# Attention's value products in f16 parts, with exponentials evaluated twice and subtracted in PSUM

## What was changed

Each unit's exponential is evaluated twice by ScalarE from the same scores: once rounded to f16 into `probs`, once in f32 back into the PSUM bank. VectorE subtracts the first from the second and writes the f16 rest. The bank is free for the next scores after that subtraction. The values are brought to f32 in `v32`, and split into f16 parts by ScalarE and VectorE once per turn. A numerator is then 3 part products of 2 heads of each of 4 units, a denominator 2. `probs` has eight slots of two f16 parts, of the size of eight f32 slots.

```diff
-    PRING = 9
+    PRING = 8
...
-        vs = sb("vs", [P, 2, 2 * NP2, 4 * DH])
+        v32 = sb("v32", [P, 2, D])
+        vs = sb("vs", [P, 2, 2 * NP2, 4 * DH], F16)
...
-        probs = sb("probs", [P, PRING, 2, LQ])
+        p32 = sb("p32", [P, 2, T])
+        probs = sb("probs", [P, 2, PRING, 2, LQ], F16)
...
-                scores[first + u * (HC - first) // STU].append([("st", u), ("ex", u)])
+                scores[first + u * (HC - first) // STU].append([("st", u), ("ex", u), ("pl", u)])
...
+            add("v_split", at=1)
             add("stk", "stq", at=1)
...
+            def values_hi(j, u):
+                due(act, d_v, j, 1, 1)
+                due(act, pe_pv, j - 1, 4, 4)
+                for b in range(2):
+                    act.activation(vs[0:NK, 0, b * NP2:(b + 1) * NP2, :].rearrange("k g (a c) -> k g a c", a=4)[:, :, 0:4:3, :],
+                                   v32[0:NK, b, :].rearrange("k (g a c) -> k g a c", a=2, c=DH), ACT.Copy).then_inc(a_vh, 1)
...
             def exps(j, u):
+                scores = SB[u % 2][0:NK, :]
                 due(act, pe_st, j, STU, u + 1)
                 if u < PRING:
-                    due(act, pe_pv, j - 1, 4, (STU + u - PRING) // 4 + 1)
+                    due(act, pe_pv, j - 1, 4, 4)
                 else:
                     due(act, pe_pv, j, 4, (u - PRING) // 4 + 1)
-                act.activation(probs[0:NK, slot(j, u), :, :], SB[u % 2][0:NK, :].rearrange("k (h t) -> k h t", h=2), ACT.Exp,
-                               scale=DH ** -0.5).then_inc(a_ex, 1)
+                act.activation(probs[0:NK, 0, u % PRING, :, :], scores.rearrange("k (h t) -> k h t", h=2), ACT.Exp,
+                               scale=DH ** -0.5).then_inc(a_ph, 1)
+                act.activation(scores, scores, ACT.Exp, scale=DH ** -0.5).then_inc(a_ex, 1)
...
+                nc.vector.scalar_tensor_tensor(v32[0:NK, :, :], DN[0:NK, :].rearrange("k (b f) -> k b f", b=2), 1 / SW,
+                                               bv_bc[0:NK, :].unsqueeze(1).to_broadcast([NK, 2, D]), ALU.mult, ALU.add)\
+                         .then_inc(d_v, 1)
...
+            def values_lo(j, u):
+                due(dve, a_vh, j, 2, 2)
+                for b in range(2):
+                    own = [vs[0:NK, part, b * NP2:(b + 1) * NP2, :].rearrange("k g (a c) -> k g a c", a=4)[:, :, 0:4:3, :]
+                           for part in range(2)]
+                    nc.vector.tensor_tensor(own[1], v32[0:NK, b, :].rearrange("k (g a c) -> k g a c", a=2, c=DH), own[0],
+                                            ALU.subtract).then_inc(d_vl, 1)
...
+            def p_lo(j, u):
+                due(dve, a_ex, j, STU, u + 1)
+                nc.vector.tensor_tensor(probs[0:NK, 1, u % PRING, :, :], SB[u % 2][0:NK, :].rearrange("k (h t) -> k h t", h=2),
+                                        probs[0:NK, 0, u % PRING, :, :], ALU.subtract).then_inc(d_pl, 1)
...
                 if u >= 2:
-                    due(pe, a_ex, j, STU, u - 1)
+                    due(pe, d_pl, j, STU, u - 1)
...
-                due(pe, a_ex, j, STU, 4 * g + 4)
-                for bank, stat in ((num, vs), (den, None)):
-                    for e in range(2):
+                due(pe, d_pl, j, STU, 4 * g + 4)
+                num_ops = [(e, vs[0:NK, a, b * NP2:(b + 1) * NP2, e * QD:(e + 1) * QD], c) for e in range(2) for a, c in PARTS]
+                den_ops = [(e, None, c) for e in range(2) for c in range(2)]
+                for bank, ops in ((num, num_ops), (den, den_ops)):
+                    for n, (e, stat, c) in enumerate(ops):
                         for r in range(4):
...
+                            mm = nc.tensor.matmul(bank[QD * r:QD * r + QD, :],
+                                                  ones2[0:NK, e, :] if stat is None else stat[:, 4 * t + r, :],
+                                                  probs[0:NK, c, (4 * g + r) % PRING, e, :],
+                                                  start=n == 0, stop=n == len(ops) - 1)
                 mm.then_inc(pe_pv, 1)
```

More of the change, by code:

```diff
@@ L91, in program @@
         ident = sb("ident", [P, P])
-        ones2 = sb("ones2", [P, 2, QD])
+        ones2 = sb("ones2", [P, 2, QD], F16)
         neghalf = sb("neghalf", [P, 8])
@@ L161, in program @@
         acc = sb("acc", [P, 2, D])
-        probs_f = probs[:, :, :, :].rearrange("p u h t -> p (u h t)")
+        probs_f = probs[:, :, :, :, :].rearrange("p a u h t -> p (a u h t)").bitcast(F32)
         st_ev = probs_f[:, 0:KD * HR].rearrange("p (k c) -> p k c", k=KD)
@@ L186, in program @@
         eb2rep2 = e32[:, :, :].rearrange("p k n -> p (k n)")[:, 0:E * P].rearrange("p (e c) -> p e c", e=E)
-        st_sq = qst[:, :, :].rearrange("p a t -> p (a t)").bitcast(F32)[:, 0:2 * KD * D].rearrange("p (k c) -> p k c", k=KD)
+        st_sq = p32[:, 0:KD, :]
         st_sk = nx[:, :, :, :].rearrange("p a k t -> p (a k t)").bitcast(F32).rearrange("p (k c) -> p k c", k=KD)
@@ L208, in program @@
         neg_ok, neg_in = sem("neg_ok"), sem("neg_in")
-        bv_ok = sem("bv_ok")
         (x_in, c_in, ab_in, qst_in, kst_in, mst_in, out_done) = (
@@ L216, in program @@
                                             "rt", "vw", "h", "l2"))
-        (a_xn, a_xq, a_xqh, a_kv, a_kvh, a_cth, a_k, a_kh, a_g, a_qh, a_mt, a_ex, a_ao, a_nx, a_nxh, a_e2, a_wh,
+        (a_xn, a_xq, a_xqh, a_kv, a_kvh, a_cth, a_k, a_kh, a_vh, a_g, a_qh, a_mt, a_ph, a_ex, a_ao, a_nx, a_nxh, a_e2, a_wh,
          a_rex, a_vw, a_th, a_hh, a_gth, a_base, a_xk) = (
-            sem("a_" + n) for n in ("xn", "xq", "xqh", "kv", "kvh", "cth", "k", "kh", "g", "qh", "mt", "ex", "ao",
+            sem("a_" + n) for n in ("xn", "xq", "xqh", "kv", "kvh", "cth", "k", "kh", "vh", "g", "qh", "mt", "ph", "ex", "ao",
                                     "nx", "nxh", "e2", "wh", "rex", "vw", "th", "hh", "gth", "base", "xk"))
-        (d_par, d_st, d_mv, d_kvl, d_ctl, d_kl, d_v, d_q, d_gl, d_ql, d_mx, d_rd, d_ao, d_aol, d_x1,
+        (d_par, d_st, d_mv, d_kvl, d_ctl, d_kl, d_v, d_q, d_vl, d_gl, d_ql, d_mx, d_pl, d_rd, d_ao, d_aol, d_x1,
          d_st2, d_mv2, d_xn2, d_nxl, d_nm, d_nms, d_rl, d_ei, d_w, d_wl, d_lg, d_pr, d_vw, d_h, d_gp, d_acc, d_un, d_rs) = (
-            sem("d_" + n) for n in ("par", "st", "mv", "kvl", "ctl", "kl", "v", "q", "gl", "ql", "mx",
+            sem("d_" + n) for n in ("par", "st", "mv", "kvl", "ctl", "kl", "v", "q", "vl", "gl", "ql", "mx", "pl",
                                     "rd", "ao", "aol", "x1", "st2", "mv2", "xn2", "nxl", "nm", "nms", "rl", "ei", "w",
@@ L233, in program @@
         FIRST = [("power", 0), ("norm", 0), ("norm", 1), "split_ab", "trc", "tr1", "mod_c", "mod_c_lo", ("mod_x", 0), ("mod_x", 1), "x_hi", "x_lo",
-                 "kv", "kv_hi", "kv_lo", ("q", 0), ("q", 1), ("q_ev", 0), ("q_ev", 1), "q_hi", "q_lo", "stk", "stq", "split_n", "res", "ctr", "ct_hi", "ct_lo",
+                 "kv", "kv_hi", "kv_lo", ("q", 0), ("q", 1), ("q_ev", 0), ("q_ev", 1), "q_hi", "q_lo", "stk", "stq", "split_n", "res", "v_split", "ctr", "ct_hi", "ct_lo",
                  "g", "g_hi", "g_lo"]
@@ L327, in last_order @@
             return order
-        def slot(j, u):
-            return (j * STU + u) % PRING
         def following(j):
@@ L731, in gate @@
                 act.activation(gp[:, :], gp[:, :], ACT.Tanh, scale=0.5).then_inc(a_gth, 1)
-            all_turns(act, {"norm": normalise, "split_n": split_hidden, "load": load, "mod_x": modulate_x, "x_hi": x_hi, "mod_c": modulate_c, "kv_hi": kv, "ct_hi": keys_hi,
+            all_turns(act, {"norm": normalise, "split_n": split_hidden, "load": load, "mod_x": modulate_x, "x_hi": x_hi, "mod_c": modulate_c, "kv_hi": kv, "v_split": values_hi, "ct_hi": keys_hi,
                             "g_hi": fold_keys, "q_hi": q_hi, "mt_hi": maxima, "ex": exps, "ao_hi": normed_hi, "vw_hi": vw_hi,
@@ L746, in _ @@
             dve.wait_ge(setup_ev, 5)
-            nc.vector.memset(ones2[:, 0, 0:DH], SW).then_inc(setup_ev, 1)
-            nc.vector.memset(ones2[:, 1, DH:QD], SW).then_inc(setup_ev, 1)
+            nc.vector.memset(ones2[:, 0, 0:DH], 1.0).then_inc(setup_ev, 1)
+            nc.vector.memset(ones2[:, 1, DH:QD], 1.0).then_inc(setup_ev, 1)
             dve.wait_ge(const_ok, 2)
@@ L831, in _ @@
             dve.wait_ge(setup_ev, MEMSETS + len(units))
-            nc.vector.tensor_scalar(bv_bc[:, :], bv_bc[:, :], SW, None, ALU.mult).then_inc(bv_ok, 1)
             def split_ab(j, u):
@@ L859, in kv @@
                 due(dve, pe_v, j, 1, 1)
[L860 to L866, removed]
+                due(dve, d_vl, j - 1, 2, 2)
+                nc.vector.scalar_tensor_tensor(v32[0:NK, :, :], DN[0:NK, :].rearrange("k (b f) -> k b f", b=2), 1 / SW,
+                                               bv_bc[0:NK, :].unsqueeze(1).to_broadcast([NK, 2, D]), ALU.mult, ALU.add)\
+                         .then_inc(d_v, 1)
                 due(dve, a_kh, j, 1, 1)
```

(20 more changed lines are left out.)

## The computation

```python
q = (xq @ Wq + bq).reshape(B, Lq, nh, dh)          # B 32, Lq 256, nh 16, dh 16
kv = (xkv @ Wkv + bkv).reshape(B, Lkv, 2, nh, dh)  # Lkv 120
k, v = kv[:, :, 0], kv[:, :, 1]
scores = jnp.einsum('bqhd,bkhd->bhqk', q, k) / jnp.sqrt(jnp.float32(dh))
attn = jax.nn.softmax(scores, axis=-1)
out = jnp.einsum('bhqk,bkhd->bqhd', attn, v).reshape(B, Lq, H)
x = x_q + (out @ Wp + bp)
...
```

## Baseline

| | before |
|---|---|
| measured, median of 3 | 1616.98 us |
| the profiled execution's own time | 1615.25 us |
| its span in the profile | 1613.4 us |
| granted TensorE clock, mean share of full | 0.973 |
| TensorE matmuls busy (PE) | 1449.4 us, 90% |
| VectorE busy (DVE) | 1052.0 us, 65% |
| ScalarE busy (ACT) | 812.6 us, 50% |
| GpSimd busy (POOL) | 442.3 us, 27% |
| chain that ended last | issue 31%, PE 30%, DVE 17%, ACT 11%, POOL 5%, DMA 4% |

### Its profile

How to read it: one execution, slowest core, us unless ns; L and a number is a source line. 1 busy time by engine, 2 the same in 40 slices (tenths; PEclk the granted TensorE clock), 3 DMA queues, 4 the chain that set the end, 5 groups by cost and what they waited for, 6 DMA issues and landing times.

```text
span 1613.4 us, 30483 instructions
## 1 busy us (share of the span) xinstructions
PE 1449.4 (90%) x11642; PEld 1006.2 (62%) x11642; DVE 1052.0 (65%) x2147; ACT 812.6 (50%) x1656; POOL 442.3 (27%) x426
## 2 busy tenths in 40 slices
PE   5848799999999999899999999998999999999997
PEld 3525557575666657576666757576675757566565
DVE  4445557576675857677676757676675757667464
ACT  1325463746455473745556373645547374554442
POOL 1010232324132332423132231414233242313132
PEclk9858899999999999999999999999999999999998
DMA  8120102011110102011110201111010201110000
GB/s 254 56 48 11 42 9 59 4 30 36 30 34 12 55 7 53 12 31 37 23 40 10 57 4 31 36 30 33 14 53 8 59 4 30 36 25 19 5 15 14
DMA packets 70066, 55.16 MB, mean 34 GB/s; under 512 B 27456, under 2 KB 66688, under 8 KB 69920
## 3 DMA queue, kind: packets, MB, share of 16 engines
q1 hardware_dynamic: 52640, 38.81, 9.4%
q10 hardware_dynamic: 17280, 14.40, 3.2%
HBM read 23.84 MB, written 8.62 MB: 20 GB/s over the span
## 4 chain that ended last, share of the span: by engine, by line
issue 31%; PE 30%; DVE 17%; ACT 11%; POOL 5%; DMA 4%; SPq 0%; ACTq 0%; POOLq 0%; DVEq 0%
PE H L1033 8%; PE S L1033 5%; DVE h L999 4%; DVE mx L893 4%; DMA xin<-in_x 4%; PE M L1033 3%; PE O L1033 3%; PE S L1185 3%; DVE acc L1015 2%; POOL hs L514 2%; ACT xn L591 2%; PE O L1202 2%; PE DN L1202 2%; POOL x1k L519 2%; PE DN L1033 2%
## 5 line engine op out<-in xcount | busy, mean ns | idle before, releaser
L514 POOL TENSOR_TENSOR hs<-h,hs 128x512 f16<-128x512 f32 x224 | 258.4, 1156 | 475.5 <-ACT hs L722 475.5
L1033 PE MATMUL H<-nx,w_n 128*128 128x512 f16 x1344 | 328.4, 380 | 31.2 <-DVE h L999 31.0
L999 DVE SCALAR_TENSOR_TENSOR h<-h,H 128x512 f32<-128x512 f32 x224 | 153.1, 683 | 208.7 <-ACT h L716 208.5
L1033 PEld LDWEIGHTS H<-nx,w_n 128*128 128x128 f16 x1344 | 124.2, 98 | 156.6 <-DVE h L999 46.0
L722 ACT ACTIVATE hs<-h 128x512 f16<-128x512 f32 x224 | 140.8, 629 | 133.1 <-DVE h L999 133.1
L1033 PE MATMUL H<-wt,vw 121*128 121x256 f16 x1344 | 183.8, 272 | 0.0
L662 ACT ACTIVATE probs<-S 120x512 f32<-120x512 f32 x256 | 145.7, 598 | 58.6 <-PE S L1185 58.4
L1033 PEld LDWEIGHTS H<-wt,vw 121*128 121x128 f16 x1344 | 130.8, 97 | 64.1
L716 ACT ACTIVATE h<-H 128x512 f32<-128x512 f32 x224 | 131.1, 585 | 69.4 <-PE H L1033 69.4
L1033 PE MATMUL S<-w_ev,ct 128*120 128x512 f16 (+1 forms) x768 | 160.6, 355 | 1.8
L893 DVE TENSOR_REDUCE mx<-S 128x4 f32<-128x480 f32 x256 | 154.8, 646 | 11.2 <-PE S L1163 10.8
(11 more groups left out here) (256 smaller groups left out, 2163.3 us busy)
## 6 DMA issues: line engine op xcount, KB each, us to landing
qst<-feat SPq DMA_DIRECT2D x192, 64.0 KB, 2.0
xin<-in_x ACTq DMA_DIRECT2D x16, 512.0 KB, 4.3
out<-x1k SPq DMA_DIRECT2D x16, 512.0 KB, 2.9
kst<-kvx SPq DMA_DIRECT2D x384, 15.0 KB, 1.8
cin<-in_ctx ACTq DMA_DIRECT2D x16, 240.0 KB, 4.8
probs<-in_L_xcond_e_w SPq DMA_DIRECT2D x6, 512.0 KB, 8.8
hs<-in_L_xcond_e_w SPq DMA_DIRECT2D x4, 512.0 KB, 10.5
qst<-mth SPq DMA_DIRECT2D x16, 128.0 KB, 3.0
```

The source lines that it names most:

```text
L514: nc.gpsimd.tensor_tensor(hs[:, 1, m, :], h32[:, m % 2, :], hs[:, 0, m, :], ALU.subtract).then_inc(g_hl, 1)
L999: nc.vector.scalar_tensor_tensor(h32[:, m % 2, :], h32[:, m % 2, :], 1.0, HB[m % 2][:, :], ALU.add, ALU.mult)\
L1033: mm = nc.tensor.matmul(bank, lhsT, rhs, start=first and n == 0, stop=last and n == len(pairs) - 1)
```

## Measured

The kernel now needs 6.0% more time.

The changed kernel takes 1714.37 us (median of 4 runs, 1703.94 to 1718.62) against 1616.88 us before, a ratio of 1.0597 with a 95% interval of 1.0544 to 1.0649: 97.5 us slower. The profiled execution of the changed kernel is its slowest run, 1718.62 us, with a span of 1716.8 us and a mean granted clock of 0.950 (before: 0.973).

A forecast was written before the change was run, and what follows sets the result against it. No single engine was taken to bind the kernel before, ScalarE after: 26.6 us plus 2.5 us of gaps makes 29.1 us, 5.1 us more, less some 0.6 us. Sixteen turns at 4.5 us are 72 us: 1690 us, range 1640 to 1740.

The forecast's parts named there:

- No single engine binds the kernel before: In the 24 us stretch of a turn with nearly all exponentials: TensorE busy 22.5 us, ScalarE 17.0, VectorE 12.4; none binds.
- Slower, 1690 us in a range of 1640 to 1740: Whole kernel: predicted 1690 us, range 1640 to 1740; chances: slower 0.83, the same 0.04, faster 0.13.
- The value products get cheaper by 0.5 to 1.0 us a group: TensorE's value products: from 2.1 us to 1.1 to 1.6 us a group in f16, 2 to 4 us less a turn.
- ScalarE becomes the limit: Stretch with the exponentials: ScalarE needs 17.0 + 9.6 = 26.6 us, TensorE about 19.5 us, so faster value products there are hidden.
- The hold of the bank: Score banks: two exponentials and the subtraction hold one for 1.8 us in place of 0.6 us before TensorE may write again.
- 2.5 us of gaps on ScalarE: Stretch with the exponentials: 2.5 us allowed for tanh and cast waiting for hidden products, estimated from 7 us idle before.
- The second exponential at 598 ns: ScalarE, each of 16 units: one more exponential of 598 ns, adding 9.6 us a turn.
- The subtraction at 618 ns: VectorE, each of 16 units: a subtraction out of PSUM like the one of 618 ns, adding 9.9 us a turn.
- The stretch grows by 5.1 us a turn, less 0.6 us given back behind it: Stretch with the exponentials: 29.1 us, 5.1 us more; the fourth value product behind it gives back some 0.6 us.
- All sixteen turns alike: All turns: the same loss of 4.5 us was taken for each of the sixteen, 72 us together.
- The way to the other side: ScalarE's work spreads into idle time around the stretch, TensorE stays the limit: about 3 us a turn gained; faster: 0.13.

## Looking back

### Why the prediction was right in its direction and short in its size

The main cause: each of the two score banks stayed occupied through two exponentials and a subtraction on another engine, 1.8 us at the least in place of 0.6 us. TensorE, which writes the next scores only then and keeps the following hidden chunk behind them in its order, stood still: 101.6 us in front of the score products in place of 28.0 us. With the same exponentials, subtractions and products, but the bank handed back after the second exponential, the kernel took 1653.5 us in place of 1714.4 us. By the ratios to the kernel before (1.0252 and 1.0597) that is 56 of the 97 us. Part of the 56 us is a lower TensorE clock that came with the waits; with the clock held full and the bank held as long as ever the ratio was 1.0515, so some 40 us are not the clock's. With the bank handed back early, 41 us of loss are left; ScalarE, with its second exponentials, is then busy for 21.45 of the 22.31 us in which the exponentials run.

- **No single engine binds the kernel before.** This failed. With the cheaper products alone, one exponential and no subtraction, the kernel took 1575.3 us against 1615.0 us before: 39.7 us less, nearly all of the 42.8 us of value products that TensorE was spared there. So TensorE's work did set the time there.
- **Slower, 1690 us in a range of 1640 to 1740.** Measured 1714.4 us. The direction and the range held, the middle was 24 us short.
- **The value products get cheaper by 0.5 to 1.0 us a group.** They went from 2.1 to 1.54 us on the mean (1.45 us at full clock), within what was said. That this saving would be hidden behind the longer stretch fits TensorE's longer waits, but no run has the additions with the dearer products, so it isn't shown.
- **"ScalarE becomes the limit", at 26.6 us a turn: its 17.0 us of before and 16 second exponentials of 0.598 us.** This step failed. The 24 us window behind the 17.0 us reaches 3 us past the exponentials and holds 2.4 us of other ScalarE work there; for the stretch with the exponentials alone the forecast is 14.6 + 9.6 = 24.2 us. With two exponentials and no subtraction ScalarE was the limit, busy for 21.6 of 21.8 us to the end of the last unit's first exponential, and the kernel took 1638.2 us; the changed kernel needs 24.8 us there with ScalarE 90% busy (22.28 of 24.83 us). With one exponential and the subtraction, ScalarE's work is nearly that of before, and the kernel still took 1645.6 us. Over the kernel with the cheaper products alone (0.9753 of the time before) the second exponential alone added 3.95 points, the subtraction alone 4.39, and both together 8.44. In turns at full clock the stretch grew from 18.88 us by 2.92, 3.59 and 5.95 us: nearly the sum, 6.51 us. So they lie for the most part one behind the other on one path; that the points add up whole owes something to the clock, which was below full in 3, none and 11 of the 14 middle turns. The hold of the bank was named, 1.8 us in place of 0.6 us, but then only ScalarE's sum was priced.
- **2.5 us of gaps on ScalarE.** They came out at 2.55 us (24.83 - 22.28), by luck: they were put down to the tanh and the cast that wait for hidden products. Without the subtraction, with the same tanh and cast, ScalarE idled for 0.2 us only.
- **The second exponential at 598 ns.** Mis-sized. A row's duration is not what one more costs: ScalarE was busy 7.7 us more in the stretch (22.28 - 14.58), 0.51 us for each of the 15 second exponentials in it, as neighbours overlap. The Trainium skill, in ScalarE: Activation LUTs, section "What ACT_TABLE_LOAD costs", says that back-to-back ACTIVATEs overlap by about 93 ns. The trace agrees: the chain shows the second for 0.50 us of its 599 ns.
- **The subtraction at 618 ns.** Mis-sized too: the row it was read from is a mean over two shapes (683 ns at 120x512, 423 ns at 120x259). It took 687 ns, 11.0 us a turn of VectorE in place of 9.9 us.
- **The stretch grows by 5.1 us a turn, less 0.6 us given back behind it.** At full clock it grew by 4.4 us (20.9 to 25.3 us with the last second exponential), less than forecast; but turn to turn the kernel lost 5.96 us (91.84 to 97.80). The lower clock added 1.8 us on the mean of the 14 middle turns, and behind the stretch only 0.2 us came back.
- **TensorE's clock was left out.** In 11 of 14 middle turns the granted clock fell below full after TensorE had waited again and again for a bank, and the stretch was up to 3.1 us longer: a hidden product's six 512-column matmuls took 2.75 us in place of 1.46 us. With 320 matmuls put into those waits the clock stayed full in all 14 and the time fell to 1698.1 us. By the ratios the clock cost some 13 us net of what the filling itself costs (2 to 24 us by the intervals); the sum of the excess over 24.83 us in the profiled run is 25 us.
- **All sixteen turns alike.** They weren't: the first turn has no hidden chunks between its units, and its stretch went from 14.59 to 24.38 us, 9.8 us in one turn. Some 1.4 us of that is the clock: with the waits filled it was full there, and the stretch took 22.97 us.
- **The way to the other side, 1570 us, with TensorE still the limit.** That is what the products do alone (1575.3 us), not what they do with the second exponential and the subtraction.

The clock, row by row in one turn of the changed kernel (TensorE's timeline: start, us, what, idle before and who ended it):

```profile
818.11 0.43 PE L1200 MATMUL S<-qst,kst 112*120 112x256 f16 x2 [1.30 <-DVE probs L908]
...
820.44 0.68 PE L1200 MATMUL S<-qst,kst 112*120 112x256 f16 x2 [0.70 <-DVE probs L908]
820.91 2.75 PE L1048 MATMUL H<-nx,w_n 128*128 128x512 f16 x6
...
833.42 1.46 PE L1048 MATMUL H<-nx,w_n 128*128 128x512 f16 x6
```

The pair of score products that ended the second wait took 0.68 us in place of 0.43, and the hidden product behind it 2.75 us: the lower of TensorE's two levels, 1.2 in place of 2.4 GHz. The Trainium skill, in TensorE: Matmul & The Clock Gate, section "What's actually happening", says that the lower level is the default and that activity releases it; the trace agrees, as the same kernel with these waits filled stayed at the upper level.

### What to carry to other kernels

When a step is added between two engines that share a small ring of banks, price the hold of a bank from the write to the moment it may be written again, not only the busy time of the busiest engine; several engines at 75 to 90% can together be the limit. Moving the last reader off the bank (here to SBUF, at the same work) bought back some 56 us. And time in which TensorE waits in many small pieces can be paid twice, by a lower clock of the matmuls behind it: read the granted clock by stretch and turn.

### What the runs showed of the hardware that was not expected

- More work made the kernel faster: 20 matmuls a turn whose result nothing reads took it from 1714.4 to 1698.1 us, with the clock full in all middle turns in place of 3 of 14.
- The waits alone don't tell which turns lose the clock: a turn of the changed kernel at full clock shows waits of 1.30 and 0.69 us at the same two places as the turn above.
- The subtraction took no longer from SBUF than from the bank, except beside GpSimd. From the bank it took 677 to 693 ns. With the bank freed early and all its operands in SBUF, its mean is 837 ns from one tile, but that is a mean of two kinds (durations as least/median/most, in ns):

```profile
L914 DVE TENSOR_TENSOR probs<-p,probs x176: 677/685/1647, 132.7 to 1555.4; 120x512 f16<-120x512 f32 x176
L914 DVE TENSOR_TENSOR probs<-acc,probs x80: 677/683/693, 135.6 to 1554.2; 120x512 f16<-120x512 f32 x80
...
317.92 1.71 POOL L516 TENSOR_TENSOR hs<-h,hs 128x512 f16<-128x512 f32 x1 [3.75 <-ACT hs L735]
...
318.54 1.64 DVE L914 TENSOR_TENSOR probs<-p,probs 120x512 f16<-120x512 f32 x1
```

In each of the 14 middle turns two subtractions took some 1.6 us, and each of these was issued while GpSimd worked on its `hs`. GpSimd's step beside the first of the two took 1.71 us, where three others in the turn took 1.16 us. With the subtraction reading the bank none took more than 693 ns. That the two engines get in each other's way at SBUF is a reading of these rows; no run moved one of them.
